# Routed experts on 40 tiles of expert-sorted rows, in place of every expert on every token

## The chip, the cores and the metric

The kernel runs on one NeuronCore of a Trainium2 chip. The metric is the device time of one execution in microseconds (us). The kernel is written by hand against the engines' own queues: TensorE (PE), VectorE (DVE), ScalarE (ACT), GpSimd (POOL) and SyncE (SP) each run their instructions in the order in which the program lists them, and semaphores order them against one another.

## The reference

The model is a "macaron" layer over one sequence of 2048 tokens of width 128, in float32: a half-weighted feed-forward block with experts, a linear attention with slots, and the same feed-forward block with the same weights again.

```
x = x + 0.5 * ffn(layernorm(x))
x = x + attn(layernorm(x))
x = x + 0.5 * ffn(layernorm(x))

ffn(x):                                   # T = 2048 tokens, width 128, I = 256, 8 routed experts
    shared = (silu(x @ shared_gate.T) * (x @ shared_up.T)) @ shared_down.T
    probs  = sigmoid(x @ router_w.T + routing_bias)              # [T, 8]
    scores, indices = top_k(probs, 2);  scores /= sum(scores)
    w = zeros(T, 8);  w[t, indices[t]] += scores[t]
    g = silu(einsum('th,ehi->tei', x, gate_w));  u = einsum('th,ehi->tei', x, up_w)
    return shared + einsum('tei,eih,te->th', g * u, down_w, w)
```

Only two of the eight weights of a token are other than zero. The reference computes all eight experts for every token all the same; the output needs only two of them.

## The kernel before

The 2048 tokens are 16 chunks (NC) of 128, in 4 groups (NG) of 512 (GW). Every product that matters is made of three float16 matmuls: a weight is split into w_hi and w_lo, an activation into a high and a low part, and hi*hi, lo*hi and hi*lo are summed in PSUM.

The program has five stages in a row on every engine: the first normalisation and router (to about 22 us), the first FFN (22 to 181), the preparation of the attention (to 193), the attention (to 373), the normalisation and router again and the second FFN (381 to the end).

An FFN runs 9 experts (E): expert 0 is the shared one, 1 to 8 the routed ones. For each expert, each group of 512 tokens and each half ih of the 256 hidden columns there is one half-step:

- PE, `unit` (L1111): 3 matmuls of 128x512 into a gate bank, 3 into an up bank. Then `down_half` (L1092) of an earlier group: 12 matmuls of 128x128 for two chunks.
- ACT, `step` (L292): silu of the gate bank (L300), then the float16 high part of the hidden values (L305).
- DVE, `step` (L782): `add_half` (L756) adds the down product of two chunks into x, each row scaled by its token's weight for this expert; `hidden` (L767) is up times silu; `rest_of` (L776) the low part.

That makes 4 x 2 x 9 = 72 half-steps in each FFN. Experts 1 to 7 or 8 run in hardware loops (L802, L1133), so their weights are addressed through a register. The routing (`route_best` to `route_weights`, L711 to L754) lies on DVE between the half-steps of the shared expert. In the first FFN POOL splits the weights of experts 1 to 8 (L542 to L546) as SP loads them; POOL has nothing to do in the second FFN. Output leaves by 4 DMAs of SP (L256).

## Time and profile before

| | us |
|---|---|
| median of 3 runs (lowest, highest) | 536.9 (536.04, 538.03) |
| profiled execution: span from the first to the last instruction | 535.4 |
| PE busy / DVE busy / ACT busy / POOL busy | 470.2 / 447.8 / 298.4 / 171.4 |

The profile gives the span of the execution that it recorded and no other time for it; the median of the separate runs is 1.5 us above that span. Busy time of PE is modelled: each matmul is shown with its own latency, so neighbours overlap, and the distance from one start to the next tells the rate.

### The profile page before, as it was taken

Reading aid. Unit: us, or ns where it says so; the run is one execution under the profiler, and the core shown is the slowest. Engines: PE = TensorE matmul, PEld = TensorE weight load, DVE = VectorE, ACT = ScalarE, POOL = GpSimd, SP = SyncE. Lnnn points to the kernel's source line nnn. Section 1 sums busy time; section 2 is a strip of 40 time slices with the busy share of each in tenths; the row PEclk is TensorE's granted clock in tenths of the full one; section 3 lists DMA queues with packets and bytes.
Section 4 is the critical chain, followed back from the end, with each engine's and each line's share of the span. In section 5 each row is a group of like instructions: output and inputs, shape, how many; then the busy total and the mean of one; then the engine's idle time right before and its main releaser. Section 6 shows DMA issues by size and latency. Waiting matters only on the chain.

```text
span 535.4 us, 12227 instructions
## 1 busy us (share of the span) xinstructions
PE 470.2 (88%) x3847; PEld 311.4 (58%) x3847; DVE 447.8 (84%) x1155; ACT 298.4 (56%) x651; POOL 171.4 (32%) x199
## 2 busy tenths in 40 slices
PE   1778899999999668889989989985789999999996
PEld 0344566666666445766766766764455666666664
DVE  3699999999999837897888888876598999999997
ACT  3544555555555665657656656643555555555552
POOL 2999950000000373555556555534000000000000
PEclk9999999999999898999999999996599999999999
DMA  6222000000000000000000000000000000000002
GB/s 202 89 61 81 1 0 0 0 0 0 0 1 1 1 1 0 2 1 1 0 0 0 0 0 0 0 1 1 2 1 2 0 0 0 0 0 0 0 0 78
DMA packets 6693, 7.04 MB, mean 13 GB/s; under 512 B 784, under 2 KB 5136, under 8 KB 6672
## 3 DMA queue, kind: packets, MB, share of 16 engines
q1 hardware_dynamic: 6528, 6.39, 3.8%
q10 hardware_dynamic: 144, 0.39, 0.2%
q8 instruction: 11, 0.18, 0.1%
q14 instruction: 10, 0.08, 0.1%
HBM read 5.73 MB, written 1.05 MB: 13 GB/s over the span
## 4 chain that ended last, share of the span: by engine, by line
PE 61%; DVE 19%; issue 10%; ACT 4%; POOL 3%; DMA 1%; DVEq 0%; POOLq 0%; ACTq 0%
PE bank L1106 15%; PE bank L1118 9%; PE bank L1120 9%; PE bank L1119 9%; DVE h L773 4%; PE bank L1283 4%; DVE q_heads L859 3%; PE bank L1155 2%; DVE h_lo L779 2%; ACT gate_s L300 2%; PE bank L1231 2%; PE bank L1157 2%; PE bank L1156 2%; DVE x L762 2%; DVE stats L671 1%
## 5 line engine op out<-in xcount | busy, mean ns | idle before, releaser
L305 ACT ACTIVATE h_hi<-h 128x512 f16<-128x512 f32 x144 | 90.7, 630 | 135.4 <-DVE h L773 135.4
L773 DVE SCALAR_TENSOR_TENSOR h<-bank,gate_s 128x512 f32<-128x512 f32 x144 | 99.4, 690 | 27.2 <-ACT gate_s L300 21.7
L1106 PE MATMUL bank<-w_hi,h_hi 128*128 (+1 forms) x576 | 105.8, 220 | 15.7 <-DVE h_lo L779 10.9
L1118 PE MATMUL bank<-xt_hi,w_hi 128*128 128x512 f16 x288 | 110.7, 385 | 0.1
L1119 PE MATMUL bank<-xt_hi,w_lo 128*128 128x512 f16 x288 | 110.7, 384 | 0.0
L1120 PE MATMUL bank<-xt_lo,w_hi 128*128 128x512 f16 x288 | 110.7, 384 | 0.0
L1106 PE MATMUL bank<-w_hi,h_lo 128*128 (+1 forms) x576 | 105.0, 220 | 0.0
L1106 PE MATMUL bank<-w_lo,h_hi 128*128 (+1 forms) x576 | 105.0, 219 | 0.0
L779 DVE TENSOR_TENSOR h_lo<-h,h_hi 128x512 f16<-128x512 f32 x144 | 103.4, 718 | 0.1
L762 DVE SCALAR_TENSOR_TENSOR x<-bank,wts,x 128x128 f32<-128x128 f32 x288 | 86.4, 343 | 1.3 <-PE bank L1106 0.9
L300 ACT ACTIVATE gate_s<-bank 128x512 f32<-128x512 f32 x144 | 83.6, 581 | 0.0
L1106 PEld LDWEIGHTS bank<-w_hi,h_hi 128*128 128x128 f16 x576 | 56.3, 98 | 44.7 <-issue 21.7
L1106 PEld LDWEIGHTS bank<-w_lo,h_hi 128*128 128x128 f16 x576 | 56.4, 98 | 9.9
L1106 PEld LDWEIGHTS bank<-w_hi,h_lo 128*128 128x128 f16 x576 | 56.5, 98 | 0.0
L1120 PEld LDWEIGHTS bank<-xt_lo,w_hi 128*128 (+1 forms) x288 | 28.5, 99 | 34.7 <-issue 1.7
L524 POOL TENSOR_SCALAR var_e<-mv 128x4 f32<-128x4 f32 x12 | 3.4, 284 | 119.2 <-DVE mv L675 118.9
L1118 PEld LDWEIGHTS bank<-xt_hi,w_hi 128*128 (+1 forms) x288 | 28.5, 99 | 19.5 <-issue 1.7
L1119 PEld LDWEIGHTS bank<-xt_hi,w_lo 128*128 (+1 forms) x288 | 28.5, 99 | 18.5 <-issue 1.7
L587 POOL TENSOR_TENSOR slot_r<-slots,slot_b 128x512 f32<-128x512 f32 x16 | 22.4, 1398 | 7.6 <-issue 5.9
L1073 PE MATMUL bank<-cst,xn 128*128 128x128 f32 x48 | 12.0, 404 | 13.6 <-ACT xn L277 13.5
L930 DVE TENSOR_TENSOR a_masked<-bank,cst 128x512 f32<-128x512 f32 x16 | 11.1, 692 | 14.9 <-PE bank L1283 14.9
L1283 PE MATMUL bank<-p_t,vslot_t 64*128 64x128 f32 x128 | 22.7, 297 | 0.9
(170 smaller groups left out, 881.6 us busy)
## 6 DMA issues: line engine op xcount, KB each, us to landing
wf<-in_w_ffn SPq DMA_DIRECT2D x8, 384.0 KB, 3.0
x<-in_x SPq DMA_DIRECT2D x4, 256.0 KB, 5.2
out_dram<-x SPq DMA_DIRECT2D x4, 256.0 KB, 2.3
cst<-in_consts SPq DMA_DIRECT2D x1, 454.0 KB, 5.6
wf<-in_w_ffn ACTq DMA_DIRECT2D x1, 384.0 KB, 4.5
wqkvg<-in_w_qkvg SPq DMA_DIRECT2D x1, 256.0 KB, 3.2
wslots<-in_w_slots SPq DMA_DIRECT2D x1, 256.0 KB, 3.1
wo<-in_w_out SPq DMA_DIRECT2D x1, 64.0 KB, 2.9
```

Of the source, the lines that this page charges most:

```text
L300: act.activation(gate_s[:, ih, :], gate_ps[ih][:, :], ACT.Silu, scale=1.0 / (XS * WS)).then_inc(silu_done, 1)
L305: act.activation(h_hi[:, g, ih, :], h32[:, ih, :], ACT.Copy).then_inc(hhi_done, 1)
L587: nc.gpsimd.tensor_tensor(slot_r[:, :], slots[:, p, :], slot_b1[:, p, :], ALU.subtract).then_inc(S["slots_rest"], 1)
L762: i = nc.vector.scalar_tensor_tensor(x[:, t, :], down_ps[j][:, c % 2 * P:(c % 2 + 1) * P], wts[:, t, e:e + 1] if isinstance(e, int) else w ...
L773: nc.vector.scalar_tensor_tensor(h32[:, ih, :], up_ps[ih][:, :], HS / (XS * WS), gate_s[:, ih, :], ALU.mult, ALU.mult).then_inc(hmul_done, 1)
L779: nc.vector.tensor_tensor(h_lo[:, g, ih, :], h32[:, ih, :], h_hi[:, g, ih, :], ALU.subtract).then_inc(hlo_done, 1)
L859: nc.vector.tensor_tensor(q_heads[:, p, :, :, :], qk_t[:, p, 0:2, :].unsqueeze(2).broadcast_to([P, 2, H, P]), head16[:, :, :].unsqueeze(1) ...
L1106: i = mm(dst, hp[:, g, ih, c * P:(c + 1) * P], wcols(wp, e, at, D), start=(k == 0), stop=(k == 3 * IH - 1))
L1118: mm(ps[:, :], wcols(w_hi, e, at, P), xt_hi[:, ts], start=True, stop=False)
L1119: mm(ps[:, :], wcols(w_lo, e, at, P), xt_hi[:, ts], start=False, stop=False)
L1120: mm(ps[:, :], wcols(w_hi, e, at, P), xt_lo[:, ts], start=False, stop=True).then_inc(done, 1)
L1283: i = mm(c_ps[:, (2 * a + j) * P:(2 * a + j + 1) * P], vslot_t[rows, p, a, :], p_t[rows, p, a, :], start=True, stop=True)
```

## The change

The shared expert is computed as before, over all tokens in order. The routed experts run on sorted rows:

1. After the top two experts of each token are known, PE counts, with matmuls of 0/1 matrices (`rank`), how many tokens before each one chose the same expert. From these DVE works out a slot number for each of the 4096 (token, choice) pairs (`route_place`), and the expert of each of 40 tiles of 128 slots (`route_experts`). Each expert begins on a new tile; 40 = 32 + 8 tiles hold any split. The 5120 slots are all computed, the unused ones on rows of zeros.
2. POOL sends the normalised rows (float16 high and low part and the row's number, 528 bytes) to their slots in DRAM: 32 indirect DMAs of 128 rows (`dispatch`). SP has filled that DRAM with zero rows before (`pad`).
3. When all 32 have landed, SP loads the slots back in 5 DMAs of 8 tiles (`load_slots`).
4. PE turns each pair of tiles by 4 transposes (`turn_slots`), DVE copies them (`slots_copy`), and PE runs gate and up of the pair in 24 matmuls of 128x128 and down in 12 (`unit_slots`, `down_slots`). The two experts of the pair are read from SBUF into PE registers (`value_load`), and the weights are addressed through them. ACT and DVE work on 512 columns per pair as they did per half-step, and ACT copies the result out of PSUM (`y_copy`).
5. POOL scatters each tile's 128 result rows to a DRAM array in token order (`send`, 40 indirect DMAs of 512-byte rows). When all have landed, SP loads it in 8 DMAs (`load_y`), and DVE adds both choices of each token, scaled, into x (`combine`).

Because rows are now made before they are turned, the normalised values are produced in both parts in row form (`row_high`, `row_full`, `row_low`, `row_again`). In the first FFN ACT and DVE split the expert weights (`split_expert`) in place of POOL, between the units of the shared expert. Some attention tiles share memory with the new ones.

The diff, cut to its core:

```diff
+TILES = TOPK * NC + ER        # 40
+NP = TILES // PAIR            # 20
@@ sync
+            def load_slots(f):
+                sp.wait_ge(dispatched, 16 * TOPK * NC * (f + 1))
+                if f:
+                    sp.wait_ge(xst_turned, NP)
+                for b in range(NL):
+                    sp.dma_start(xslot[:, b * LOAD:(b + 1) * LOAD, :], slots_d[f][...]).then_inc(slots_loaded[b], 16)
+            def load_y(f):
+                for b in range(YB):
+                    sp.wait_ge(y_sent[b], 32 * (NP // YB) * (f + 1))
...
+            pad(0)
...
+            load_slots(0)
+            pad(1)
+            load_y(0)
+            load_slots(1)
+            load_y(1)
@@ scalar
             def ffn(f):
-                for g in range(NG):
-                    step(f, 0, g, True)
-                with act.Fori(1, E - 1 if f == 0 else E) as e:
-                    for g in range(NG):
-                        step(f, e, g, False)
+                for u in range(UG):
+                    silu(f, u)
+                    hidden_high(f, u)
+                    if f == 0:
+                        split_expert(u + 1)
+                for s in range(NP):
+                    silu(f, UG + s)
+                    if s >= 3:
+                        y_copy(f, s - 3)
+                    hidden_high(f, UG + s)
@@ gpsimd
+            def dispatch(f):
+                pool.wait_ge(padded[f], 16 * NL)
+                pool.wait_ge(row_done, NG * (f + 1))
+                pool.wait_ge(slots_known, f + 1)
+                for c in range(NC):
+                    for k in range(TOPK):
+                        nc.gpsimd.indirect_dma_start(slots_d[f], bass.IndirectOffsetOnAxis(slot_of[:, k, c:c + 1], 0),
+                                                     xrow[:, k, c, :], None, ...).then_inc(dispatched, 16)
+            def send(f):
+                for s in range(NP):
+                    pool.wait_ge(y_copied, NP * f + s + 1)
+                    for j in range(PAIR):
...
+                        nc.gpsimd.indirect_dma_start(y_d[f], ..., y_slot[:, s % YB, j, :], None, ...).then_inc(y_sent[s % YB], 16)
-            for e in range(1, E):
-                nc.gpsimd.tensor_scalar(wsc[:, :], wf[:, e % WF, :], WS, None, ALU.mult).then_inc(wscaled, 1)
-                nc.gpsimd.tensor_copy(w_hi[:, e, :], wsc[:, :]).then_inc(whi_done, 1)
-                nc.gpsimd.tensor_tensor(w_lo[:, e, :], wsc[:, :], w_hi[:, e, :], ALU.subtract).then_inc(wlo_done, 1)
@@ vector
+            def combine(f, g):
+                dve.wait_ge(y_loaded[g], 32 * (f + 1))
+                for k, done in enumerate((combine_step, combined)):
+                    for c in range(g * GT, (g + 1) * GT):
+                        i = nc.vector.scalar_tensor_tensor(x[:, c, :], y_tok[:, k, c, :], share[:, c, k:k + 1], x[:, c, :], ...)
             def ffn(f):
+                route_z(f)
+                route_choose(f)
+                hidden(f, 0)
+                hidden(f, 1)
+                hidden_low(f, 0)
+                route_place(f)
+                route_experts(f)
...
+                slots_copy(f, 0)
+                slots_copy(f, 1)
+                for s in range(NP):
+                    hidden(f, UG + s)
+                    if s:
+                        hidden_low(f, UG + s - 1)
+                    if s + XR < NP:
+                        slots_copy(f, s + XR)
@@ tensor
             def ffn(f):
+                unit_shared(f, 0)
+                unit_shared(f, 1)
+                rank(f)
...
+                turn_slots(f, 0)
+                turn_slots(f, 1)
+                for s in range(NP):
+                    held.append([bass.ds(pe.value_load(expert_of[0:1, PAIR * s + j:PAIR * s + j + 1], min_val=1, max_val=ER), 1) for j in range(PAIR)])
+                    unit_slots(f, s, held[s])
+                    if s + XR < NP:
+                        turn_slots(f, s + XR)
+                    if s >= 2:
+                        down_slots(f, s - 2, held[s - 2])
```

[...]

```order
L1095 ISA
L1097 ISA [waits hlo_done]
L1106 ISA [waits added]
L1106 MATMUL bank<-w_hi,h_hi 128x128
L1106 REGISTER_ALU
L1106 MATMUL bank<-w_lo,h_hi 128x128
L1106 MATMUL bank<-w_hi,h_lo 128x128
```

On PE after the change, at the start of every pair of tiles, the gate product begins like this (expert_of is the list of the tiles' experts, xst the turned rows):

```order
L1443 TENSOR_LOAD expert_of
L1443 ISA x2
L1443 TENSOR_LOAD expert_of
L1443 ISA x2
L1403 ISA [waits xst_copied,hmul_done]
L1403 MATMUL bank<-xst,w_hi 128x128
L1404 REGISTER_ALU
L1404 MATMUL bank<-xst,w_lo 128x128
L1405 MATMUL bank<-xst,w_hi 128x128
```

Two loads from SBUF into registers stand ahead of every pair, and an ISA and a REGISTER_ALU row stand in every group of three matmuls; before, half of the groups of a down product had none.

On POOL before, the rows after the first normalisation split the expert weights:

```order
L542 TENSOR_SCALAR wsc<-wf 128x768 [waits expert1_loaded]
L544 CAST w_hi<-wsc 128x768 [waits wscaled]
L546 TENSOR_TENSOR w_lo<-wsc,w_hi 128x768 [waits whi_done]
L542 TENSOR_SCALAR wsc<-wf 128x768 [waits wlo_done,expert2_loaded]
L544 CAST w_hi<-wsc 128x768 [waits wscaled]
```

On POOL after, in the same place (slots_d and y_d are the DRAM arrays, slot_of the slot numbers):

```order
L675 DMA slots_d<-xrow,slot_of 5120x264 [waits row_done,slots_known,padded0,ids_set]
L675 DMA slots_d<-xrow,slot_of 5120x264 x31
L707 TENSOR_SCALAR wsc<-wlow 128x32 [waits attn_loaded]
L709 CAST wlow_hi<-wsc 128x32 [waits wscaled]
L711 TENSOR_TENSOR wlow_lo<-wsc,wlow_hi 128x32 [waits whi_done]
```

The splits of expert weights are gone from POOL, and 32 indirect DMAs stand where they were; the attention's weight splits come behind them, and 40 more indirect DMAs behind those.

## Rows read from the trace of the kernel before

**Rows 1.** The page: busy us, share of the span, instructions.

```profile
PE 470.2 (88%) x3847; PEld 311.4 (58%) x3847; DVE 447.8 (84%) x1155; ACT 298.4 (56%) x651; POOL 171.4 (32%) x199
```

**Rows 2.** Windows: start, half-step, FFN, attention; busy PE, PEld, DVE, ACT, POOL, then PEclk.

```profile
0.00:24.00 24.00, 8.31 (x70) 5.22 (x71) 10.84 (x48) 11.07 (x22) 12.82 (x18) 1.00 0.46 145
...
103.72:105.69 1.97, 1.97 (x22) 1.26 (x20) 1.82 (x5) 1.12 (x2) 0.00 (x0) 1.00 0.00 0
22.00:179.00 157.00, 145.50 (x1295) 90.71 (x1294) 144.41 (x370) 83.81 (x150) 52.54 (x44) 1.00 0.05 15
...
240.00:340.00 100.00, 92.08 (x627) 68.94 (x625) 85.52 (x198) 63.95 (x187) 58.04 (x69) 1.00 0.00 0
```

**Rows 3.** The page's costliest groups: count, busy us, mean ns, idle before.

```profile
L305 ACT ACTIVATE h_hi<-h 128x512 f16<-128x512 f32 x144 | 90.7, 630 | 135.4 <-DVE h L773 135.4
L773 DVE SCALAR_TENSOR_TENSOR h<-bank,gate_s 128x512 f32<-128x512 f32 x144 | 99.4, 690 | 27.2 <-ACT gate_s L300 21.7
L779 DVE TENSOR_TENSOR h_lo<-h,h_hi 128x512 f16<-128x512 f32 x144 | 103.4, 718 | 0.1
```

**Rows 4.** DVE in order of time: scores, maxima, last groups' additions, attention's first work.

```profile
21.78 0.29 DVE L702 SCALAR_TENSOR_TENSOR score_z<-bank,rbias 128x128 f32<-128x128 f32 x1 [0.64 <-PE bank L1086]
...
25.04 1.18 DVE L714 MAX8 top<-score 128x8 f32<-128x8 f32 x16
...
176.43 1.12 DVE L762 SCALAR_TENSOR_TENSOR x<-bank,wts,x 128x128 f32<-128x128 f32 x4
...
179.09 1.12 DVE L762 SCALAR_TENSOR_TENSOR x<-bank,wts,x 128x128 f32<-128x128 f32 x4
...
193.47 0.42 DVE L838 TENSOR_TENSOR rope_c<-bank,cst 128x256 f32<-128x256 f32 x1 [0.76 <-PE bank L1157]
...
381.12 0.29 DVE L702 SCALAR_TENSOR_TENSOR score_z<-bank,rbias 128x128 f32<-128x128 f32 x1 [0.64 <-PE bank L1086]
```

**Rows 5.** The chain that ended last, one piece: start us, us.

```profile
29.86 2.18 DVE top_at L720 x18
```

**Rows 6.** DVE group by line, of the attention.

```profile
L859 DVE TENSOR_TENSOR q_heads<-qk_t,head 128x1024 f16<-128x1024 f16 x16 | 19.6, 1228 | 3.7 <-ACT qk_t L369 3.7
```

**Rows 7.** The issue of a DMA on SP: duration ns min/median/max.

```profile
L256 SPq DMA_DIRECT2D out_dram<-x x4: 372/384/399, 523.7 to 532.7; - x4
```

**Rows 8.** The largest instruction of POOL, in order of time.

```profile
36.80 2.38 POOL L542 TENSOR_SCALAR wsc<-wf 128x768 f32<-128x768 f32 x1 [0.16 <-POOL w_lo L546]
```

**Rows 9.** The page's DMA issues: count, KB each, median us to landing.

```profile
wf<-in_w_ffn SPq DMA_DIRECT2D x8, 384.0 KB, 3.0
x<-in_x SPq DMA_DIRECT2D x4, 256.0 KB, 5.2
out_dram<-x SPq DMA_DIRECT2D x4, 256.0 KB, 2.3
```

**Rows 10.** PE in order of time: register-addressed down product, with no lead.

```profile
69.60 0.23 PE L1106 MATMUL bank<-w_hi,h_hi 128*128 x1
69.72 0.22 PE L1106 MATMUL bank<-w_lo,h_hi 128*128 x1
...
69.83 0.22 PE L1106 MATMUL bank<-w_hi,h_hi 128*128 x1
```

**Rows 11.** Line L1106, its register instructions: duration ns min/median/max.

```profile
L1106 PEldq FUSED_REGOPS  x60: 46/46/65, 41.2 to 519.5; - x60
L1106 PEldq ALU_OP  x60: 32/32/32, 41.4 to 519.6; - x60
```

**Rows 12.** PE after an idle stretch, in order of time.

```profile
177.18 0.22 PE L1106 MATMUL bank<-w_hi,h_hi 128*128 128x128 f16 x1 [3.07 <-DVE x L762]
...
178.05 0.31 PE L1106 MATMUL bank<-w_hi,h_lo 128*128 128x128 f16 x1
178.16 0.31 PE L1106 MATMUL bank<-w_hi,h_hi 128*128 128x128 f16 x1
```

**Rows 13.** DVE beside a busy POOL, in order of time.

```profile
56.47 2.16 DVE L779 TENSOR_TENSOR h_lo<-h,h_hi 128x512 f16<-128x512 f32 x1
```

More of the change, by code:

```diff
@@ L46 @@
 WF = 3
-BY_DVE = (1, 1, 2)
-SPF = NG * E
+BY_DVE = 1
+TOPK = 2
+UG = IH * NG
+PAIR = 2
+TILES = TOPK * NC + ER
+NP = TILES // PAIR
+UF = UG + NP
+SLOTS = TILES * P
+LOAD = 8
+NL = TILES // LOAD
+ROW = 2 * D + 8
+AT_ID = 2 * D
+PAD_ID = 2 * TOPK * T
+YB = 4
+XR = 2
+HR = 4
 C_ID = 0
@@ new lines, in silu, with hidden_high @@
+            def silu(f, u):
+                n = UF * f + u
+                if n >= 2:
+                    act.wait_ge(hmul_done, n - 1)
+                act.wait_ge(gate_done, n + 1)
+                act.activation(gate_s[:, u % 2, :], gate_ps[u % 2][:, :], ACT.Silu,
+                               scale=1.0 / (XS * WS)).then_inc(silu_done, 1)
+            def hidden_high(f, u):
+                n = UF * f + u
+                act.wait_ge(hmul_done, n + 1)
+                if u >= UG + HR:
+                    act.wait_ge(down_done, UF * f + u - HR + 1)
+                elif u >= HR:
+                    act.wait_ge(down_done, UF * f + (u - HR) // IH * IH + IH)
+                elif f:
+                    act.wait_ge(down_done, UF * f)
+                act.activation(h_hi[:, u % HR, :], h32[:, u % 2, :], ACT.Copy).then_inc(hhi_done, 1)
@@ L780, in rest_of @@
                                         ALU.subtract).then_inc(hlo_done, 1)
-            def step(f, e, g, e2, extras=(None, None)):
-                for ih in range(IH):
-                    u = IH * (SPF * f + NG * e + g) + ih
-                    if not (e2 is None and g < 2):
-                        add_half(f, e if g >= 2 else e2, (g - 2) % NG, ih)
-                    hidden(f, u, ih, f == 0 and e2 is None and g == 0)
-                    if not (e2 is None and g == 0 and ih == 0):
-                        rest_of(u - 1, (g - (ih == 0)) % NG, 1 - ih)
-                    if extras[ih]:
-                        extras[ih](f)
@@ new lines, in ffn @@
+            def ffn(f):
+                route_z(f)
[5 more added lines that the diff above has]
+                route_experts(f)
+                if f == 0:
+                    split_expert(1)
+                route_share(f)
+                for u in range(2, UG):
+                    hidden(f, u)
+                    hidden_low(f, u - 1)
+                    if u >= 4:
+                        add_shared(f, u - 4)
+                    if f == 0:
+                        split_expert(u)
+                hidden_low(f, UG - 1)
+                for d in range(UG - 4, UG):
+                    add_shared(f, d)
+                if f == 0:
+                    split_expert(UG)
+                slots_copy(f, 0)
[6 more added lines that the diff above has]
+                        slots_copy(f, s + XR)
+                hidden_low(f, UF - 1)
@@ L1046, in _ @@
             attention(dve, attn_step, before)
+            row_low(1, 0)
+            row_low(1, 1)
             moments(2, 3)
-            centre(2, 2)
-            low_part(2, 0)
-            centre(2, 3)
-            low_part(2, 1)
-            low_part(2, 2)
-            low_part(2, 3)
-            route_z(1)
+            row_full(1, 2)
+            row_low(1, 2)
+            row_full(1, 3)
+            row_low(1, 3)
+            for g in range(NG):
+                row_again(1, g)
             ffn(1)
+            for g in range(NG):
+                combine(1, g)
         @block.tensor
@@ L1355, in _ @@
             for g in range(NG - 1):
-                turn(1, g)
+                turn(g)
             prepare(0)
-            turn(1, 3)
+            turn(3)
             for g in range(1, NG):
```

703 lines of the change are left out of this document (439 added, 264 removed).

## The prediction

> **What bounds the kernel now.** I read the page first: PE is busy 88% of the span and DVE 84%, ACT 56%, POOL 32% [rows 1]. The windows say where [rows 2]: one half-step takes 1.97 us with PE busy for all of it, DVE for 1.82 and ACT for 1.12, so PE sets the pace and DVE is 8% behind it. The window of the first FFN holds 157 us of the 535.4, and the second is like it. The groups by line show the 512-column pieces of each half-step on ACT and DVE, 0.63 to 0.72 us each [rows 3]. 64 of the 72 half-steps of an FFN are routed, 64 x 1.97 = 126 us; that is what the change replaces, twice.
>
> By columns the change is large: 64 half-steps of 6x512 + 12x128 columns become 20 pairs of 40 matmuls of 128. But the new work is a chain with places at which nearly all engines wait, so I sum the chain, not the work.
>
> **The change, part by part.** Call d the time that POOL needs for one indirect DMA of 128 rows, and p the time of one pair of tiles.
>
> *First FFN, until the slots are known.* DVE now makes all 16 chunks of normalised rows, low parts and second copies: about 8 us more than before, of which the copies are 4 x 1.23 by the nearest row of 1024 float16 columns [rows 6]. DVE was busy only 10.84 of the first 24 us [rows 2], so most of it fits into waits; score_z moves from 21.78 [rows 4] to 22.7. Then sigmoid and handovers 0.6, maxima 1.18 [rows 4], their indices 2.18 [rows 5], cast, picks and sum 1.2 (my estimate for four pieces of 128 columns or fewer), together 5.2. Next come two `hidden` and one `hidden_low`, and the second `hidden` waits for a silu that ACT can run only after it has split expert 1: 4.0 in all. `route_place` is 9 small dependent instructions, at 0.3 each with the handover 2.7. Slots known at 34.6; I use 34.5. The padding writes are on the queue ahead of expert 1's weights, which I take to be just hidden here.
>
> *Dispatch.* 32 d. All other engines can only finish the shared expert meanwhile: 8 units of 6x512 columns and their downs, some 20 us on PE at before's half-step, perhaps 25 with the splits on ACT and DVE. PE then idles. The trace of before has no indirect DMA. Lower bound: a plain DMA is issued by SP in 0.384 us [rows 7]. Upper bound: POOL's largest instruction, 2.38 us [rows 8]. POOL has to work out 128 row addresses, which is more than SP does; I take 1.2, near the middle and half of the large instruction, and keep both ends.
>
> *Landing and loading back.* The last dispatch lands after 2.3 (a store to DRAM), the load is issued in 0.5 and its 528-byte rows land in 5.2, as x with its 512-byte rows did, more than the 3.0 of wf [rows 9]. Sum 8.0. The other four loads run behind it, faster than the pairs use them. The first turn and copy cost 0.9.
>
> *20 pairs.* On PE each group of three register-addressed matmuls takes 0.23 us when the sequencer has no lead: 69.60 to 69.83, with 0.12 spent before the second matmul instead of 0.055 [rows 10], by the two register instructions of 46 and 32 ns [rows 11]. Before, the 512-column matmuls built up a lead that hid this; the pairs have none. So 12 x 0.23 = 2.8, plus 4 transposes 0.2, plus 4 register rows 0.2. The two TENSOR_LOADs have no row: a read of one word cannot be less than the 46 ns of a register instruction, nor more than the 2.3 of a store's landing [rows 9, 11]. In the middle of these on a ratio scale (0.33) or somewhat above, since the next register instruction has to wait for the answer: I take 0.6. p = 2.8 + 0.2 + 0.2 + 1.2 = 4.4; bounds 3.3 and 7.8. Beside it DVE has 0.69 + 0.72 [rows 3] + a copy of 512 columns 0.6 = 2.0, ACT 1.6, POOL 2d = 2.4: all hidden. [...]
>
> *Tail of the first FFN.* Last pair's silu, product, high, low, down 3.5, copy 0.4, two sends 2d, landing 2.3, load of y issued and landed 3.5 (2 x 256 KB, by wf's 3.0 [rows 9]). Then, per group, 8 scaled additions, the moments and the centring. Before, a group with 4 additions takes 2.66 from one to the next (176.43 to 179.09), and 4 more additions cost 1.06 by the 1.12 of four [rows 4]: 3.75, or 15.0 for four groups. Before, the last moments were followed by 12 us until the attention's first DVE work at 193.47 [rows 4]; I keep 11.5.
>
> Sum to the attention: 34.5 + 32d + 8.0 + 0.9 + 20p + 3.9 + 2d + 2.3 + 3.5 + 15.0 + 11.5 = 79.6 + 34d + 20p = 79.6 + 40.8 + 88 = 208.4. Before: 193.5. **+14.9.**
>
> [...]
>
> *2. POOL becomes the bound (much slower).* d = 2.38 as its largest instruction: dispatch 76 us, a pair 4.8 on POOL. 34d + 20 x 4.8 = 177, 2 x 48 more, 666. For it: DVE and POOL hold each other up, h_lo took 2.16 beside POOL instead of 0.72 [rows 3, 13]; the pairs have an h_lo each, and the shared expert's run beside the dispatch. It decides from d = 2.2, where two sends fill a pair. [...]
>
> [...]
>
> **How the numbers follow.** Forecast as summed, 545 to 600: 0.47. Rival 1: 0.27, of which 0.03 ends within the band of no change. Rival 2: 0.13. Rival 3: 0.13. A difference of 0.5% (2.7 us) is about what a measurement of this kernel can tell. Faster 0.24; the same 0.05 (0.03 of rival 1 and 0.02 from a forecast missed low); slower 0.71. The range of 8 in 10 leaves out the far end of rival 1, below 508, and the far end of rival 2, above 640: 508 to 640.
>
> **What would show it right or wrong.** In the profile after: the DMA rows of slots_d on POOL, 32 of them, spaced 1.2; PE idle from about 60 to 84 us; the TENSOR_LOAD rows at 0.6; pairs 4.4 apart by the slots' gate matmuls; SP's y_tok loads some 5 us behind the last pair; the attention's first rope_c near 208, and the second score_z near 400. The forecast is wrong if the 32 dispatches take under 30 or over 60 us, or if the pairs are under 3.8 or over 5.2 apart; wrong in its build if anything but POOL (dispatch) and PE (pairs) sets those two stretches, for instance the slot loads, or the weight splits that wait behind the padding.

## The result, and the profile after

The changed kernel takes **587.9 us** (median of 4 runs, 587.5 to 590.2) against 536.9 us before (4 runs, 536.0 to 538.0): ratio 1.093, 95% interval 1.089 to 1.098. Its profiled execution has a span of 588.3 us. It is slower by 51 us; 570 was forecast.

The page after, parts 1 and 2 in part, and three of its groups (count, busy us, mean ns, idle time before and its releaser):

```profile
PE 367.2 (62%) x3209; PEld 281.1 (48%) x3209; DVE 311.5 (53%) x867; ACT 229.8 (39%) x535; POOL 284.0 (48%) x324
...
POOL 3137785445545235565565555613077504444450
PEclk9988656989996577999999999975786588898975
...
L686 POOL DMA_INDIRECT y_d<-y_slot,slot_mem x80 | 87.0, 1088 | 109.2 <-ACT y_slot L422 84.3
...
L1403 PE MATMUL bank<-xst,w_hi 128*128 128x128 f16 x320 | 77.1, 241 | 44.4 <-DVE xst L990 39.7
L675 POOL DMA_INDIRECT slots_d<-xrow,slot_of x64 | 65.3, 1020 | 56.2 <-DVE slot_of L938 37.3
```

Before, PE was busy 88% of the span and DVE 84% [rows 1]. Now PE, DVE and ACT do less work, POOL does more (284.0 us in place of 171.4), and no engine is busy for much over 60%. PE has 103 us less of busy time and the kernel is still slower: the work has become a chain. The windows of the first FFN after (columns as in [rows 2]) show its stages:

```profile
36.00:60.00 24.00, 15.18 (x120) 10.26 (x120) 19.60 (x38) 10.60 (x17) 17.47 (x17) 0.79 0.54 153
60.00:80.80 20.80, 0.00 (x0) 0.00 (x0) 0.79 (x1) 0.00 (x0) 16.21 (x16) 0.58 0.16 52
...
100.00:140.00 40.00, 29.60 (x349) 25.58 (x348) 14.11 (x27) 12.99 (x26) 18.05 (x16) 0.95 0.16 44
140.00:180.00 40.00, 29.37 (x349) 25.18 (x348) 14.64 (x26) 13.49 (x29) 20.98 (x18) 0.96 0.08 28
```

From 60 to 80.8 us only POOL works (16.2 of 20.8): this is the second half of the dispatch. The rows have landed back at 86.0 and the first pair starts at 88.2; POOL meanwhile splits the attention's weights and clears its tiles, until 96. In the pairs (100 to 180) PE is busy for 74% of the time and every other engine for 52% or less. In [rows 2] the same FFN had PE at 145.5 of 157.

DVE in order of time, the milestones that answer to [rows 4]:

```profile
25.34 0.29 DVE L889 SCALAR_TENSOR_TENSOR score_z<-bank,rbias 128x128 f32<-128x128 f32 x1 [1.45 <-PE bank L1326]
...
33.02 0.69 DVE L967 SCALAR_TENSOR_TENSOR h<-bank,gate_s 128x512 f32<-128x512 f32 x1 [1.91 <-ACT gate_s L401]
...
36.23 0.42 DVE L938 TENSOR_REDUCE slot_of<-placed 128x32 uint32<-128x256 f32 x1
...
193.27 1.14 DVE L1002 SCALAR_TENSOR_TENSOR x<-y_tok,share,x 128x128 f32<-128x128 f32 x4 [13.82 <-DMA y_tok<-y_d]
...
221.80 0.42 DVE L1056 TENSOR_TENSOR rope_c<-bank,cst 128x256 f32<-128x256 f32 x1 [0.76 <-PE bank L1457]
...
414.09 0.29 DVE L889 SCALAR_TENSOR_TENSOR score_z<-bank,rbias 128x128 f32<-128x128 f32 x1 [1.45 <-PE bank L1326]
```

The attention begins at 221.8 in place of 193.5 (+28.3), and its stage, with the second making of rows at its end, is 4.7 us longer (192.3 against 187.6). The second FFN, from score_z to the end, takes 174.2 us in place of 154.3 (+19.9). These three make up the 52.9 us between the two spans.

POOL in the dispatch, with DVE at work beside it and later alone:

```profile
59.96 1.67 POOL L675 DMA_INDIRECT slots_d<-xrow,slot_of  x1 [0.30 <-issue]
...
78.53 0.97 POOL L675 DMA_INDIRECT slots_d<-xrow,slot_of  x1 [0.30 <-issue]
79.80 0.97 POOL L675 DMA_INDIRECT slots_d<-xrow,slot_of  x1 [0.30 <-issue]
```

An indirect DMA of 128 rows costs POOL 0.97 us and a gap of 0.30: one each 1.28 us where nothing disturbs it. The 32 run from 37.65 to 80.77, 1.35 each, since some take up to 1.67.

PE between two pairs (a pair's last down product, the next one's first gate products; the first row is the start of the pair before), and what stands in PE's queue there:

```profile
124.79 0.23 PE L1403 MATMUL bank<-xst,w_hi 128*128 128x128 f16 x1 [0.28 <-DVE xst L990]
...
127.73 0.22 PE L1422 MATMUL bank<-w_hi,h_lo 128*128 x1
129.23 0.23 PE L1403 MATMUL bank<-xst,w_hi 128*128 128x128 f16 x1 [1.28 <-DVE xst L990]
129.34 0.22 PE L1404 MATMUL bank<-xst,w_lo 128*128 128x128 f16 x1
...
129.47 0.23 PE L1403 MATMUL bank<-xst,w_hi 128*128 128x128 f16 x1
...
133.82 0.23 PE L1403 MATMUL bank<-xst,w_hi 128*128 128x128 f16 x1 [1.25 <-DVE xst L990]
```

```profile
L1443 PEldq TENSOR_LOAD <-expert_of x80: 296/298/951, 86.5 to 557.1; - x80
L1443 PEldq FUSED_REGOPS  x80: 151/151/165, 87.0 to 557.4; - x80
L1443 PEldq SEQ_ASSERT  x80: 18/18/28, 87.2 to 557.6; - x80
```

Pairs stand 4.59 us apart here (129.23 to 133.82), groups of three matmuls 0.24. The profile names the copy `xst` (L990) as what ended the 1.28 us of idle time, 39.7 us over the kernel. That reading has to be tested: the copy that ends last before 129.23 is already the one for the next pair's tiles, not for those of the pair that starts, and what is really queued ahead of L1403 on PE are the two register loads.

The tail of the first FFN, ACT and then POOL in order of time:

```profile
178.64 0.37 ACT L422 ACTIVATE y_slot<-bank 128x256 f32<-128x256 f32 x1
179.95 0.38 ACT L422 ACTIVATE y_slot<-bank 128x256 f32<-128x256 f32 x1 [0.94 <-PE bank L1422]
181.01 0.39 ACT L422 ACTIVATE y_slot<-bank 128x256 f32<-128x256 f32 x1 [0.68 <-PE bank L1422]
```

```profile
181.88 0.97 POOL L686 DMA_INDIRECT y_d<-y_slot,slot_mem  x1 [0.30 <-issue]
...
186.98 0.97 POOL L686 DMA_INDIRECT y_d<-y_slot,slot_mem  x1 [0.30 <-issue]
```

The last y is copied at 181.4, but the y of three pairs are copied within 2.4 us (178.6 to 181.0) and their sends stand in line on POOL until 187.95. They have landed at 189.1; DVE gets the first y back at 193.27.

### The profile page after: what moved, and what is told of

Read it like the earlier page. It is cut to its first block, busy times and chain, and to the rows that moved or that the text cites. A ratio compares the mean times of both kernels' runs of the same rounds, so it can differ in the third digit from the quotient of the medians.

```text
span 588.3 us, 10826 instructions
## 1 busy us (share of the span) xinstructions
PE 367.2 (62%) x3209; PEld 281.1 (48%) x3209; DVE 311.5 (53%) x867; ACT 229.8 (39%) x535; POOL 284.0 (48%) x324
## 4 chain that ended last, share of the span: by engine, by line
PE 34%; issue 24%; DVE 23%; POOL 7%; ACT 5%; DMA 4%; SPq 1%; DVEq 0%; POOLq 0%; ACTq 0%
PE bank L1404 6%; PE bank L1403 6%; POOL slots_d L675 5%; DVE h_lo L973 4%; PE bank L1405 3%; PE bank L1583 3%; DVE q_heads L1077 3%; DVE x L1002 3%; DVE xst L990 2%; PE bank L1455 2%; DVE h L967 2%; ACT xrow L382 2%; PE bank L1531 2%; PE bank L1457 1%; PE bank L1456 1%
## 5 line engine op out<-in xcount | busy, mean ns | idle before, releaser
L686 POOL DMA_INDIRECT y_d<-y_slot,slot_mem x80 | 87.0, 1088 | 109.2 <-ACT y_slot L422 84.3
L967 DVE SCALAR_TENSOR_TENSOR h<-bank,gate_s 128x512 f32<-128x512 f32 x56 | 38.7, 691 | 126.0 <-PE bank L1405 112.9
L1403 PE MATMUL bank<-xst,w_hi 128*128 128x128 f16 x320 | 77.1, 241 | 44.4 <-DVE xst L990 39.7
L675 POOL DMA_INDIRECT slots_d<-xrow,slot_of x64 | 65.3, 1020 | 56.2 <-DVE slot_of L938 37.3
L401 ACT ACTIVATE gate_s<-bank 128x512 f32<-128x512 f32 x56 | 33.3, 594 | 150.3 <-PE bank L1405 149.8
L1405 PE MATMUL bank<-xst,w_hi 128*128 128x128 f16 x320 | 75.0, 235 | 0.0
L1404 PE MATMUL bank<-xst,w_lo 128*128 128x128 f16 x320 | 74.3, 232 | 0.2
L414 ACT ACTIVATE h_hi<-h 128x512 f16<-128x512 f32 x56 | 35.3, 630 | 64.8 <-DVE h L967 61.6
L1403 PEld LDWEIGHTS bank<-xst,w_hi 128*128 x320 | 32.7, 102 | 58.3 <-issue 52.5
L990 DVE COPY xst<-bank 128x512 f16<-128x512 f16 x40 | 16.7, 418 | 56.5 <-PE bank L1389 56.5
L973 DVE TENSOR_TENSOR h_lo<-h,h_hi 128x512 f16<-128x512 f32 x56 | 38.4, 686 | 0.2
L1422 PE MATMUL bank<-w_hi,h_hi 128*128 x160 | 37.8, 243 | 1.0 <-DVE h_lo L973 1.0
L1422 PE MATMUL bank<-w_lo,h_hi 128*128 x160 | 37.3, 236 | 0.0
L1422 PE MATMUL bank<-w_hi,h_lo 128*128 x160 | 37.3, 236 | 0.0
L1404 PEld LDWEIGHTS bank<-xst,w_lo 128*128 x320 | 32.8, 102 | 1.8
L1405 PEld LDWEIGHTS bank<-xst,w_hi 128*128 x320 | 33.3, 104 | 0.0
```

The lines of the kernel that those rows point to most:

```text
L401: act.activation(gate_s[:, u % 2, :], gate_ps[u % 2][:, :], ACT.Silu, scale=1.0 / (XS * WS)).then_inc(silu_done, 1)
L414: act.activation(h_hi[:, u % HR, :], h32[:, u % 2, :], ACT.Copy).then_inc(hhi_done, 1)
L675: nc.gpsimd.indirect_dma_start(slots_d[f], bass.IndirectOffsetOnAxis(slot_of[:, k, c:c + 1], 0), xrow[:, k, c, :], None, bounds_check=SLOT ...
L686: nc.gpsimd.indirect_dma_start(y_d[f], bass.IndirectOffsetOnAxis(xslot[:, t, AT_ID:AT_ID + 2].bitcast(U32), 0), y_slot[:, s % YB, j, :], N ...
L967: nc.vector.scalar_tensor_tensor(h32[:, u % 2, :], up_ps[u % 2][:, :], HS / (XS * WS), gate_s[:, u % 2, :], ALU.mult, ALU.mult).then_inc(h ...
L973: nc.vector.tensor_tensor(h_lo[:, u % HR, :], h32[:, u % 2, :], h_hi[:, u % HR, :], ALU.subtract).then_inc(hlo_done, 1)
```

## The experiments

**The theory.** The kernel after is a serial chain in each FFN: (a) 32 dispatches at 1.3 us on POOL while PE idles, (b) 20 pairs whose length is set by PE's own instruction stream (two register loads of 0.66 us each, and address instructions ahead of the matmuls), (c) a tail of queued sends, landing, load and combination. **The rivals:** the wait for `xst` that the profile names sets the pair; POOL sets it; the lower clock is a large part of the loss; bytes, not instructions, make the landing long.

All times are compared through kernel before, which ran on the same chip beside each kernel (its medians there were 538.7, 539.2 and 538.7). The last column is the ratio times 536.9, so that the rows can be compared. The interval of a ratio is about 1 us to either side (2 for after and 1.5 for e1, e9 and e10), so differences under 1.5 us between two rows are not clear of noise.

| kernel | median us | ratio to before (95%) | on one scale |
|---|---|---|---|
| after | 587.9 | 1.093 (1.089 to 1.098) | 587.0 |
| e1 fixed experts | 514.3 | 0.954 (0.951 to 0.957) | 512.1 |
| e2 registers early | 535.4 | 0.993 (0.991 to 0.995) | 533.0 |
| e3 half dispatch | 546.7 | 1.015 (1.013 to 1.016) | 544.8 |
| e4 half sends | 579.8 | 1.075 (1.073 to 1.077) | 577.0 |
| e6 small first load (on e2) | 533.6 | 0.990 (0.988 to 0.992) | 531.4 |
| e7 warm (on e2) | 556.1 | 1.032 (1.029 to 1.034) | 553.9 |
| e8 lag one (on e2) | 534.4 | 0.991 (0.989 to 0.993) | 532.0 |
| e9 no low splits (on e2) | 513.8 | 0.953 (0.950 to 0.956) | 511.6 |
| e10 all | 529.9 | 0.983 (0.980 to 0.985) | 527.5 |

**e1, experts from constants.**

```diff
-                    held.append([bass.ds(pe.value_load(expert_of[0:1, PAIR * s + j:PAIR * s + j + 1], min_val=1, max_val=ER), 1) for j in range(PAIR)])
+                    held.append([slice((PAIR * s + j) // 5 + 1, (PAIR * s + j) // 5 + 2) for j in range(PAIR)])
```

> The 40 tiles take their expert from constants (five tiles each in turn) and no longer from registers; nothing is loaded into a register and no address is computed on PE. Output is not the reference's; the count of matmuls is unchanged. Theory (TensorE's own instruction stream is what a pair of tiles costs, 4.55 us in the kernel after): 36 matmuls of about 0.055 us and 0.2 us of transposes leave 2.2 us, so POOL's two sends of 1.28 us become the bound, 2.56 us a pair; 2 x 20 x 2.0 = 80 us less, about 508 us. Rival (the chain of waits over silu, product, high part, low part sets the pair): under 10 us less, about 580. Rival (POOL or the weight reads set it already): no change.

Measured: 74.9 us less than after, near the theory's 80. The sends, of e1 and of after:

```profile
L686 POOL DMA_INDIRECT y_d<-y_slot,slot_mem x40: 966/972/1292, 97.1 to 148.9; - x40
```

```profile
L686 POOL DMA_INDIRECT y_d<-y_slot,slot_mem x40: 964/972/1508, 105.0 to 187.0; - x40
```

The 40 sends start within 51.8 us, 1.33 apart and 2.66 a pair: POOL is the bound now, at slightly more than 2 x 1.28 because some sends take 1.28 in place of 0.97. PE itself starts a pair each 2.23 us now, with its matmuls 0.055 apart, and is done long before POOL:

```profile
110.12 0.22 PE L1403 MATMUL bank<-xst,w_hi 128*128 128x128 f16 x1
...
112.35 0.22 PE L1403 MATMUL bank<-xst,w_hi 128*128 128x128 f16 x1
```

The other two answers (the chain of waits, or no change) are out. e1 took away loads and addressing together; e2 parts them. With the experts as constants the register rows of the tiles' matmuls are gone from PE's queue as well: after has FUSED_REGOPS (46 ns) x320 at L1403 and x160 at L1422, and ALU_OP (32 ns) x320 at L1404 and x160 at L1422; e1 has none at these lines. So it is the addressing of the weights through registers that puts them there. They are the ISA and REGISTER_ALU rows of L1403 and L1404 in the second `order` fence of the section on the change; in the first, a down product of before inside the loop over experts (bank is PSUM, h_hi and h_lo are the hidden values), the same two kinds stand at L1106, x60 each in the trace. No run tests what before's register rows at L1095 and L1097 work out.

**e2, the same registers, loaded ahead.**

```diff
+                held = [[bass.ds(pe.value_load(expert_of[0:1, PAIR * s + j:PAIR * s + j + 1], min_val=1, max_val=ER), 1) for j in range(PAIR)]
+                        for s in range(NP)]
                 turn_slots(f, 0)
                 turn_slots(f, 1)
-                held = []
                 for s in range(NP):
-                    held.append([bass.ds(pe.value_load(expert_of[0:1, PAIR * s + j:PAIR * s + j + 1], min_val=1, max_val=ER), 1) for j in range(PAIR)])
```

> All 40 experts are loaded into registers ahead of the first turned tile, where TensorE idles for the dispatch (57 to 86 us in the kernel after), in place of two loads ahead of each pair; the matmuls still take their addresses from the registers. Theory: the 1.5 us gap between a pair's last down matmul and the next pair's first gate matmul is the two loads; 40 x 0.65 = 26 us of loads fit in the idle time, a pair falls from 4.55 to about 3.05 us, and 2 x 20 x 1.5 = 60 us go: about 528. If the loads do not fit in the idle time, some us less. Rival (the gap is the wait for the copied tiles or for the hidden parts, with the loads beside it): under 10 us, about 580.

Measured: 54.0 us less than after. The same computation, the same instructions, in another order, and the kernel is level with before or slightly faster (0.7%). The page's row for the first gate products, of e2, and PE between two of its pairs:

```profile
L1403 PE MATMUL bank<-xst,w_hi 128*128 128x128 f16 x320 | 73.5, 232 | 0.7 <-DVE xst L990 0.6
```

```profile
118.35 0.22 PE L1422 MATMUL bank<-w_hi,h_lo 128*128 x1
118.52 0.23 PE L1403 MATMUL bank<-xst,w_hi 128*128 128x128 f16 x1
...
121.93 0.23 PE L1403 MATMUL bank<-xst,w_hi 128*128 128x128 f16 x1
```

The idle time that was put down to the `xst` copy, 39.7 us, is 0.6 with the copy untouched. So it was the loads. A pair takes 3.41 us here, 3.1 to 3.5 elsewhere. The 40 loads run in PE's idle time,

```profile
L1439 PEldq TENSOR_LOAD <-expert_of x40: 293/301/492, 60.2 to 85.9; - x40
```

which is 0.66 us for each load with what belongs to it; 0.30 is the load itself. In the first FFN they do not quite fit: the last one is through at 86.5, while the first sorted rows had landed at 85.5. What keeps e2 above e1 (533.0 against 512.1) is the addressing, as e9 shows below.

**e3, half of the dispatch.**

```diff
                 for c in range(NC):
-                    for k in range(TOPK):
+                    for k in range(1):
                         nc.gpsimd.indirect_dma_start(slots_d[f], ...
```

> Only the rows of each token's first expert are dispatched, 16 indirect DMAs in place of 32 in each FFN; the y of the second expert is loaded from the first's rows, so the output is not the reference's. All else stays: tiles, sends, loads. Theory (the dispatch's issue on POOL, 1.3 us each, lies whole on the path): 2 x 16 x 1.3 = 42 us less, about 546. Rival (dispatch is hidden behind the shared expert and the weights' arrival, and the idle time is for something else): under 10 us less. Rival (bytes in flight set it, not issue): also about 40 less, but the landing after the last issue, 2.3 us, would shrink as well.

Measured: 42.2 us less; 16 dispatches per FFN are worth 21.1 us, 1.32 each. The sixteen, and the first turned tile, which moves from 86.4 to 64.7:

```profile
L675 POOL DMA_INDIRECT slots_d<-xrow,slot_of x16: 972/998/1494, 37.7 to 58.1; - x16
...
L1389 PE MATMUL bank<-ident,slot_mem x80: 216/219/314, 64.7 to 146.3; 128*128 128x128 f16 x80
```

From the last issue to the turn are 6.6 us, as after (79.8 to 86.4), with half of the rows in flight. So the issue on POOL is the cost, whole on the path, and the landing did not shrink with the bytes.

**e4, half of the sends.**

```diff
                 for s in range(NP):
                     pool.wait_ge(y_copied, NP * f + s + 1)
-                    for j in range(PAIR):
+                    for j in range(1):
```

> Only the first tile of each pair is sent, 20 indirect DMAs in place of 40 in each FFN; y's rows in DRAM are cleared by one DMA before, behind the weights on SP's queue. The output is not the reference's. Theory (POOL is hidden in the pairs, 2.56 of 4.55 us, and its sends count only at the tail, where the last three pairs' six wait in line): 3 x 1.28 us less at each tail, 2 x 3.8 = 8 us, about 580. Rival (POOL sets the pair): 2 x 20 x 1.28 = 51 us less, about 537. Rival (the cleared rows' 2 MB are in the dispatch's way): some us more.

Measured: 10.0 us less (8.0 between the medians), as by the theory's 8 and far from the 51 of a POOL bound. In the kernel after, POOL's sends count at the tail only. Where after has eight sends from 177.7 to 188.0, four stand at the end of e4 (its line L694 is L686 of after):

```profile
179.33 1.48 POOL L694 DMA_INDIRECT y_d<-y_slot,slot_mem  x1 [3.63 <-ACT y_slot L429]
...
183.68 0.97 POOL L694 DMA_INDIRECT y_d<-y_slot,slot_mem  x1 [0.30 <-issue]
```

**e6, a small first load** (and the register loads ahead of PE's wait for the splits).

```diff
-NL = TILES // LOAD
+NL = TILES // LOAD + 1
+AT = (0, 2, 8, 16, 24, 32, 40)
...
-                    sp.dma_start(xslot[:, b * LOAD:(b + 1) * LOAD, :],
+                    sp.dma_start(xslot[:, AT[b]:AT[b + 1], :],
```

> On e2: the register loads stand ahead of the wait for the weights' splits (they ended at 86.5 us, 0.15 us before the first turned tile), and the first of SP's loads of sorted rows holds two tiles in place of eight (pads alike), so that it lands sooner. Theory (landing and load back lie on the path, 2.3 + 3.9 us in the kernel after): 132 KB in place of 528 land about 1.5 us sooner, in both FFNs, 3 us less than e2, about 532. Rival (the landing is latency, not bytes): under 0.5 us.

Measured: 1.6 us less than e2, half of the theory's 3 and just clear of the noise. Tiles land 2.3 us after the issue in place of 3.9:

```profile
84.25 0.58 PE L1390 MATMUL bank<-ident,slot_mem 128*128 128x128 f16 x4 [25.18 <-DMA slot_mem<-slots_d]
85.92 0.61 PE L1390 MATMUL bank<-ident,slot_mem 128*128 128x128 f16 x4 [1.08 <-DMA slot_mem<-slots_d]
86.32 0.31 PE L1404 MATMUL bank<-xst,w_hi 128*128 128x128 f16 x1
```

The first pair starts at 86.3 (88.0 in e2), no sooner, because the second turn, of tiles 2 and 3, stands ahead of it on PE and waits for the next load until 85.9. The edit has two parts, and no run parts them: counted from the last dispatch, the first pair starts 1.9 us sooner in the first FFN, where the register loads had been in the way until 86.5, and 0.85 sooner in the second, where they had not. So the small load alone is worth about 0.85 us in an FFN.

**e7, a busy PE in the idle time.**

```diff
+                    for _ in range(2 if s >= NP // 2 else 0):
+                        mm(bank[6][:, :], ident16[:, :], xt_hi[:, 0:GW], start=True, stop=True)
+                for _ in range(100 if f else 0):
+                    mm(bank[6][:, :], ident16[:, :], xt_hi[:, 0:GW], start=True, stop=True)
```

In each FFN 20 matmuls of 128x512 stand beside the last 20 register loads, and 100 more behind the loads of the second FFN; they write a bank that is overwritten later.

> [...] In e2 the first pairs run at 0.107 us a matmul in place of 0.055 to 0.07 and a pair takes 3.9 in place of 3.3 us. Theory (the clock costs only the first pairs and the first turn): 1 to 2 us less in each FFN, 532 to 533. Rival (the clock was a large part of the loss): 8 us or more less. [...]

Measured: 20.9 us more than e2. The total says nothing of the clock: I had taken the second FFN's idle time for empty, but the 40 loads fill it as in the first, and the 100 matmuls came on top. The second FFN answers the question all the same, since its pairs started at the full clock (the granted clock is 1.00 from 460 us on, and in e2 it is 0.50 from 440 to the first turn at 443.9; at 0.50 a matmul of 128 columns is shown with 314 ns, at 1.00 with 216 to 219). First turn and last down product of the second FFN, of e7:

```profile
L1389 PE MATMUL bank<-ident,slot_mem x80: 216/218/219, 463.0 to 519.3; 128*128 128x128 f16 x80
...
L1422 PE MATMUL bank<-w_hi,h_lo x80: 217/217/219, 470.7 to 529.5; 128*128 x80
```

and of e2:

```profile
L1389 PE MATMUL bank<-ident,slot_mem x80: 216/219/314, 443.9 to 500.5; 128*128 128x128 f16 x80
...
L1422 PE MATMUL bank<-w_hi,h_lo x80: 217/217/219, 451.9 to 510.8; 128*128 x80
```

66.5 us from a start at the full clock and 66.9 from one at a granted clock of 0.50: the lower clock after the dispatch costs 0.4 us in an FFN of e2. In after the clock also falls again inside the pairs, which in e2, once risen, it does not (1.00 from 451.9 to 510.8 us): it is 0.50 from 121.2 to 124.6, for one. The pair from 120.28 to 124.79 takes 4.51 us all the same; its matmuls are slower, and in exchange the idle time behind it is 0.28 us in place of 1.28 (first row of the PE fence above). So it is not the array that sets the pair there, but the stream of instructions ahead of it.

**e8, down products one pair behind.**

```diff
-                    if s >= 2:
-                        down_slots(f, s - 2, held[s - 2])
+                    if s >= 1:
+                        down_slots(f, s - 1, held[s - 1])
```

(on ACT `y_copy(f, s - 2)` in place of `s - 3`; on DVE `hidden_low` right behind its `hidden`)

> On e2: a pair's down matmuls follow one pair after its gate and up matmuls in place of two, its y is copied one pair sooner, and DVE takes the low part of a pair right behind its product. Theory (the tail is POOL's line of sends for the pairs that end together, 2.56 us a pair): two pairs wait at the end in place of three, 2.6 us less at each tail, 5 us in all, about 530, if TensorE's 2.6 us between two pairs' down matmuls hide the chain of silu, product, high and low part (0.6 + 0.7 + 0.63 + 0.68 us). Rival (the chain with its gaps is longer than that): each pair stalls by 0.3 us or more, 2 x 20 x 0.3 = 12 us more, about 542.

Measured: 1.0 us less than e2, in the direction of the theory, a fifth of its 5, and by itself not clear of noise. The last send of the first FFN starts at 158.3 (160.2 in e2), 1.9 sooner, but 0.5 of that is a dispatch that happened to be shorter. From the first gate product to the last send are 70.8 us in place of 72.2 in the first FFN, and 70.8 in place of 71.7 in the second: 1.4 and 0.9 less. The line of sends behind the last y's copy did shrink as the theory says, from 6.1 to 3.3 us in the first FFN. But the last y itself is copied 1.4 later (67.5 against 66.1 behind the first gate product): the last pair's down product has no other pair's work left in front of it, and waits for its own silu, product, high and low part. There is no stall per pair before that, so the rival is out.

**e9, no low parts of the routed weights.**

```diff
             def split_expert(e):
+                if e:
+                    return
...
-                            mm(dst, wcols(w_lo, e, at, P), xst[:, s % XR, 0, js], start=False, stop=False)
+                            mm(dst, wcols(w_hi, e, at, P), xst[:, s % XR, 0, js], start=False, stop=False)
```

> On e2: DVE makes no low parts of the routed experts' weights (0.95 us each, in the first FFN's dispatch); the routed tiles use the high part in its place, so the output is less exact. Matmuls, DMAs and ACT's work are unchanged. In e2 the first FFN's 32 dispatch DMAs begin over 41.6 us and the second's over 39.9, and the longer ones (1.27 to 1.67 us in place of 0.97) lie in the time in which DVE splits weights. Theory (DVE's two-input work holds up POOL's making of descriptors): the first dispatch takes 40 us, 1.5 to 2 us less in all, about 533.5. Rival (it is the DMA traffic of weights and padding in that time): still 41.6 us, no change.

Measured: 21.4 us less than e2, which neither theory had. (With the high part in two of a group's three matmuls the output is not merely less exact but wrong; the work is the same.) By the edit all three matmuls of a group take their weights from one address, and the ALU_OP of 32 ns ahead of the `w_lo` matmul, x320 in gate and up and x160 in down in e2, fell out of every group (e9 has none there). PE in order of time, of e9:

```profile
119.78 0.22 PE L1406 MATMUL bank<-xst,w_hi 128*128 128x128 f16 x1
119.83 0.22 PE L1407 MATMUL bank<-xst,w_hi 128*128 128x128 f16 x1
119.89 0.22 PE L1408 MATMUL bank<-xst,w_hi 128*128 128x128 f16 x1
119.94 0.22 PE L1406 MATMUL bank<-xst,w_hi 128*128 128x128 f16 x1
```

A group takes 0.167 us, matmuls 0.055 apart as in e1, whose groups have no register row at all, with the FUSED_REGOPS of 46 ns still ahead of each; with one more instruction of 32 ns it takes 0.235 (e2). So a stream of 128-column matmuls bears one register instruction in three matmuls for nothing, and the second costs 0.07 us, 0.8 of the 1.0 us by which a pair got shorter. That the weights now come from one address is not the reason: PE starts a pair each 2.23 us, just as in e1, where `w_lo` was read as ever and no address was worked out. e9 ends where e1 does, at POOL's pace. The intended question got a weak answer: the first dispatch runs over 40.5 us (37.5 to 78.0), against 41.1 to 42.2 in the kernels with the splits, and 39.9 in e2's second FFN, where DVE splits nothing. So DVE's work costs the dispatch some 1 to 2 us at the most; which of its instructions do it is told below.

**e10, the parts that helped:** e2, e6 (with a first load of four tiles), e8, and this in `combine`, which no run has alone:

```diff
-                dve.wait_ge(y_loaded[g], 32 * (f + 1))
...
                 for k, done in enumerate((combine_step, combined)):
+                    dve.wait_ge(y_loaded[k][g], 16 * (f + 1))
```

> The parts that helped, together: register loads ahead of the pairs and of the wait for the splits, a first load of four tiles (so that both turns ahead of the first pair have their rows), down matmuls one pair behind, and in the combination each expert's y waits for its own load only. Theory: against e2 1.6 us twice from the first load, 1.9 us twice from the tail (what e8's last send gained), 0.5 us twice from the loads apart: 8 us less, about 528. Rival (these gains lie behind one another, for example the first load's behind the register loads, which end at about 84.8 us): about 531.

Measured: 529.9 us, 5.5 less than e2 by the ratios, between the theory's 8 and the rival's 4. It computes what the reference does and is 1.7% faster than before (0.980 to 0.985).

## Why the prediction was right in its mechanism, and where it was short

The forecast was slower, by a chain 79.6 + 34d + 20p and 43.3 + 34d + 20p, with 568.1 for the span; it came out at 588.3, inside the range of 508 to 640 and inside the forecast's own 545 to 600. The parts, in us:

| step (first FFN) | forecast | after | difference |
|---|---|---|---|
| slots known | 34.5 | 36.65 | +2.1 |
| dispatch, landing, load back | 46.4 | 49.4 | +3.0 |
| rows landed to first gate product | 0.9 | 2.2 | +1.3 |
| 20 pairs and the last y's copy | 91.9 | 93.2 | +1.3 |
| last sends and their landing | 4.7 | 7.7 | +3.0 |
| load of y | 3.5 | 4.2 | +0.7 |
| combination, to the attention | 26.5 | 28.5 | +2.0 |
| sum | 208.4 | 221.8 | +13.4 |

The attention's stage with the second row-making gave 1.2 more than the forecast's 3.5, and the second FFN 5.6 more (174.2 against 168.6). 13.4 + 1.2 + 5.6 is the 20.2 that was missing. The largest part of it is d: the two dispatches together are 7.4 over.

1. **d, taken as 1.2.** Right in mechanism, small in size: 1.28 undisturbed and 1.35 in the first dispatch. e3 measures 1.32 for one that is left out. The dispatches came out 4.7 and 2.7 us longer than 38.4, and the first one of each began 1.0 after the slots were known. DVE beside it makes up 1 to 2 us by e9: the hold-up of POOL by DVE that the rival took from [rows 13] is there, and small. What POOL works out in the 0.97 us of an issue no trace shows; that it is the rows' addresses was the forecast's reason for 1.2, and an estimate. The traces of after and of the nine experiments, 1368 issues of indirect DMAs in all, show which DVE instructions do it. The 551 issues beside which DVE does nothing take 966 to 978 ns. The 124 that overlap products (`h`) alone, additions (`x`) alone or copies (`xst`) alone, which read one input in PSUM and at most one in SBUF, take 969 to 982. Of the long instructions two kinds lengthen an issue that starts while they run, and both read two inputs in SBUF: the `tensor_tensor` `h_lo` alone beside it, up to 1388 ns, and the `scalar_tensor_tensor` `w_lo` alone beside it, 1317 to 1672. The more of the DVE instruction is left, the longer: 0.16 us left give 0.04, 0.44 give 0.31, 0.83 give 0.70. One of each, from after and from e9 (its L976 is L973 of after, its L687 is L686):

```profile
59.84 0.95 DVE L812 SCALAR_TENSOR_TENSOR w_lo<-wf,w_hi 128x768 f16<-128x768 f32 x1
```

(the POOL row to it, 59.96 1.67, stands above)

```profile
130.90 0.68 DVE L976 TENSOR_TENSOR h_lo<-h,h_hi 128x512 f16<-128x512 f32 x1
```

```profile
131.16 1.27 POOL L687 DMA_INDIRECT y_d<-y_slot,slot_mem  x1 [0.30 <-issue]
```

With `h_lo` the issue takes 1.27 us in place of 0.97, with `w_lo` 1.67. So the rival's mechanism was real, beside the dispatch and in the pairs' sends; what it had wrong was the size.

2. **p, taken as 4.4.** 4.56 and 4.45 in the mean of the two FFNs, and for the stated reason. That the 512-column matmuls of before hid the register rows shows in its trace, where a down product follows them without a wait (PE in order of time, of before):

```profile
41.01 0.38 PE L1118 MATMUL bank<-xt_hi,w_hi 128*128 128x512 f16 x1
41.23 0.38 PE L1119 MATMUL bank<-xt_hi,w_lo 128*128 128x512 f16 x1
41.45 0.38 PE L1120 MATMUL bank<-xt_lo,w_hi 128*128 128x512 f16 x1
41.66 0.22 PE L1106 MATMUL bank<-w_hi,h_hi 128*128 x1
41.72 0.22 PE L1106 MATMUL bank<-w_lo,h_hi 128*128 x1
41.77 0.22 PE L1106 MATMUL bank<-w_hi,h_lo 128*128 x1
41.83 0.22 PE L1106 MATMUL bank<-w_hi,h_hi 128*128 x1
```

Its two FUSED_REGOPS and two ALU_OPs of L1106 ran from 41.2 to 41.6, before the first of these down matmuls, and the matmuls are 0.055 apart. The group of three at 0.23 is 0.235 to 0.24; the two loads at 2 x 0.6 are 2 x 0.66. Of a load 0.30 is the TENSOR_LOAD and 0.15 a FUSED_REGOPS behind it, which I had not separated. By e2 the loads are worth 54 us of the kernel (1.35 a pair), by e1 and e9 the second address instruction about 21 more, until POOL sets the pace. The estimate from the ratio scale landed near by luck: its two ends were 50 times apart, its middle was 0.33 and 0.6 was taken, and no row of before could have told it.
3. **Landing and load back, 8.0.** Too large: the landing took the 2.3, but the load 3.9 and not the 5.2 of x's 512-byte rows. From the end of POOL's last dispatch (80.77) to the rows' landing (86.04) are 5.3, and this hid part of the dispatch's excess.
4. **The tail, the step whose mechanism was wrong.** I gave it two sends. Three pairs end together, since a pair's down products run two pairs behind, and from the last y's copy until all sends have landed are 7.7 us, and 7.1 in the second FFN, in place of 4.7. e4 (sends halved: 8 to 10 us) and e8 (one pair less in line: the line 2.8 us shorter, of which 1.4 and 0.9 came through) show it. It is the wait behind which the forecast should have asked what POOL still had in line.
5. **The front, +0.9 forecast.** score_z moved by 3.6, from 21.78 to 25.34. The second copies cost 1.43 in all, not 4 x 1.23; what I missed is ACT, which makes the high parts in 1.65 us a group (before, it made three of a group's four chunks in 1.26), and DVE's and PE's waits for it (0.76 and 1.45 us). This was read from the trace only and tested by no run.
6. **What was said to be hidden, was.** DVE, ACT and POOL beside the pairs, and POOL's attention splits. The clock of the pairs did not stay at 1.00: between idle pieces of 1.28 us it falls to 0.50 for single stretches of 3.4 us, and its mean is 0.95 and 0.96 in the first FFN's pairs, 0.91 and 0.89 in the second's. By the pair at 120.28 that cost nothing, since the array waited for the loads anyway.

The rivals: the first (cheap handling) did not come, but e2 shows how near it lay: with the loads out of the pairs p is 3.2 to 3.4 and the kernel is at 0.993 of before. It "decides where 34d + 20p falls below 112.4"; e2's numbers, 34 x 1.33 + 20 x 3.35, are 112. The second (POOL as the bound) is excluded for after by e4; it comes true in e1 and e9, at 2.65 us a pair with d = 1.28, not at d = 2.2, once PE is faster. The third, to which the forecast gave 0.13, was PE at a lower clock throughout the pairs. It is excluded: 0.4 us an FFN by e7, and the pair at 120.28 in after itself. What the lower clock costs outside the pairs, in the combination and the attention's first work, no run tests.

## What to carry to other kernels

When work is cut by routing, sum the chain and not the work: here PE was rid of 103 us of work and the kernel became 51 us longer, since 32 row-scatters at 1.3 us and two scalar loads in each pair stood where nothing could cover them. A load into one of PE's registers held up the matmuls behind it in PE's queue, 0.66 us each; put such loads where the engine idles anyway (54 us of 588 for a change of order alone). And where instructions are short, count the register instructions between them: one in three matmuls of 128 columns was free, two cost 0.07 us.

Ask at each end of a loop with a lag what is still queued on the slowest helper. And a releaser that the profile names is the last semaphore, not always the cause: 39.7 us put down to a copy went away without touching it.

## What the runs showed of the hardware

- An indirect DMA of 128 rows (528 or 512 bytes each) takes POOL 0.97 us with 0.30 between two; from the issue to the landing are 2.2 us in the median of after's sends.
- An issue that starts while DVE runs `h_lo` or `w_lo`, each with two inputs in SBUF, took longer, up to 1.39 us beside `h_lo` alone and 1.67 beside `w_lo` alone; beside `h`, `x` or `xst`, which read PSUM and at most one input in SBUF, it did not (124 issues, 969 to 982 ns).
- 40 loaded values were held in PE's registers at once (e2); a load with its range check costs the queue 0.66 us. Three TENSOR_LOADs of the first pairs in after took 0.92 to 0.95 us in place of 0.30, from 93.9 to 100.8 us, where the loads of the sorted rows and the padding move data; no run tests whether that is the reason.
- After the dispatch (27.8 us of idle time in e2) PE's matmuls are 0.107 us apart in place of 0.055, at a granted clock of 0.50 (57 to 91 us). In e7's first FFN the added matmuls, from 75.8 on, ran at 0.50 too, and so did the first pairs, until 93.9.
- 132 KB land 2.3 us after their issue (e6), 264 KB after 3.0 (e10) and 528 KB of the same rows after 3.9 (after).
